# A pre-norm block of local attention and a product-key expert layer: keys projected in transposed form, and the weight loads cut into halves

## What was changed

- Keys come out of the projection already transposed: the weights are the stationary operand (128 x 128 blocks), the normalised tile moves. The `kt` steps (transposes) and the copy of the keys in natural form go. For a tile past the third this is 64 matmuls of 128 columns in place of 16 of 512 and 8 transposes; for the first three tiles, taken at once, 64 matmuls of 384 columns in place of 48 of 512 and 24 transposes.
- In the start, the three input tiles are normalised first, then come keys, queries, the products with the relative embedding, and the values of all three tiles; before, the values stood between the first score steps.
- Each weight matrix is loaded in two halves with a semaphore each, keys' weights first, then queries', values', output's, then the routing's with the expert keys between. In DRAM a half is laid out as 4 blocks of 128 rows of 1,024 f32, where before a row of one partition was 8,192 f32 without a gap. The load of the fourth input tile and of `shift` waits for the last of the routing weights that `s_wq[3]` stands for.

```diff
@@ -68,34 +68,34 @@
     def first_steps():
-        a = [("st", 2, 1, None), ("ln1", 2, 0, None), ("tx", 2, 0, "T0"), ("st", 0, 1, None),
-             ("ln1", 0, 0, None), ("q", 2, 0, "A0"), ("q", 2, 1, "A1"), ("tx", 0, 0, "T1"),
-             ("st", 1, 1, None), ("ln1", 1, 0, None), ("qt", 2, 0, "T0"), ("tx", 1, 0, "T1"),
-             ("qe", 2, 0, "A2"), ("qe", 2, 1, "A3"), ("qe", 2, 2, "A0"), ("qe", 2, 3, "A1"),
-             ("skew", 2, 0, None)]
+        a = []
         for j, t in enumerate((2, 0, 1)):
-            a += [("k", t, 0, f"A{(2 * j + 2) % 4}"), ("k", t, 1, f"A{(2 * j + 3) % 4}")]
-        a += [("kt", 2, 0, "T0"), ("kt", 0, 0, "T1"), ("kt", 1, 0, "T0")]
+            a += [("st", t, 1, None), ("ln1", t, 0, None), ("tx", t, 0, f"T{j % 2}")]
+        a += [("k", 2, j, f"A{j % 4}") for j in range(8)]
+        a += [("q", 2, 0, "A0"), ("q", 2, 1, "A1"), ("qt", 2, 0, "T1"),
+              ("qe", 2, 0, "A2"), ("qe", 2, 1, "A3"), ("qe", 2, 2, "A0"), ("qe", 2, 3, "A1"),
+              ("skew", 2, 0, None)]
+        nb = 2
+        for half in range(2):
+            for t in (2, 0, 1):
+                a.append(("v", t, half, f"A{nb % 4}"))
+                nb += 1
         for kind, t, i, bank in a:
             put(kind, t, i, bank)
     def tile_steps(t):
         a = []
-
-        late_v = {0: [(2, 0), (2, 1)], 1: [(0, 0)], 2: [(0, 1)], 3: [(1, 0)], 4: [(1, 1)]} if t == 2 else {}
         if t > 2:
             a += [(3, "st", 1, None), (2, "ln1", 0, None), (2, "tx", 0, "T0"),
                   (4, "q", 0, "A0"), (4, "q", 1, "A1"), (4, "k", 0, "A2"), (3, "qt", 0, "T1"),
                   (1.5, "qe", 0, "A0"), (1.5, "qe", 1, "A1"), (4, "k", 1, "A2"),
                   (1.5, "qe", 2, "A0"), (1.5, "qe", 3, "A1"), (2.5, "s1", 0, "A2"), (2.5, "s1", 1, "A3"),
-                  (4, "v", 0, "A0"), (2.5, "s1", 2, "A1"), (2.5, "s1", 3, "A2"), (3, "kt", 0, "T0"),
+                  (4, "v", 0, "A0"), (2.5, "s1", 2, "A1"), (2.5, "s1", 3, "A2"),
                   (2.5, "s2", 0, "A3"), (2.5, "s2", 1, "A0"), (4, "v", 1, "A1"), (2.5, "s2", 2, "A2"),
                   (2.5, "s2", 3, "A3")]
         for h in range(16):
             a.append((2, "sc", h, f"A{(h + 1) % 3}"))
-            for tv, half in late_v.get(h, []):
-                a.append((4, "v", (tv, half), "A3"))
             if h % 2 == 1:
                 p = h // 2
                 if p >= 1:
...
@@ -179,10 +176,8 @@
     xh = nc.dram_tensor("xh", [NT * 128, D], F32, kind="ExternalInput").ap()
-    wqkvd = nc.dram_tensor("wqkvd", [3, 128, 8 * D], F32, kind="ExternalInput").ap()
-    woutd = nc.dram_tensor("woutd", [128, 8 * D], F32, kind="ExternalInput").ap()
-    wqd = nc.dram_tensor("wqd", [2, 128, 8 * D], F32, kind="ExternalInput").ap()
-    keysd = nc.dram_tensor("keysd", [128, 16 * NKEYS], F32, kind="ExternalInput").ap()
+    wd = [nc.dram_tensor(f"wd{i}", [2, 4, 128, 1024], F32, kind="ExternalInput").ap() for i in range(6)]
+    keysd = nc.dram_tensor("keysd", [4, 128, 1024], F32, kind="ExternalInput").ap()
     relTd = nc.dram_tensor("relTd", [128, 65], F32, kind="ExternalInput").ap()
...
@@ -302,14 +297,14 @@
     rstd_count = {(s.i, s.t): 1 + n for n, s in enumerate(s for s in plan if s.kind == "st")}
+
     def nat_x(t):
         return ring[:, 3072 * t:3072 * t + 1024] if t < 2 else nat[:, 0:1024]
-    def nat_k(t):
-        return ring[:, 3072 * t + 2048:3072 * t + 3072] if t < 2 else nat[:, 1024:2048]
+    xT3 = ring[:, 6144:9216].rearrange("p (c s i) -> p c s i", s=3, i=128)
     def tb_x(t):
-        return ring[:, 3072 * t + 1024:3072 * t + 2048] if t < 2 else tb[:, :]
+        return xT3[:, :, t, :] if t <= 2 else tb.rearrange("p (c i) -> p c i", i=128)
     def slot(u):
         return ring[:, 2048 * (u % RING):2048 * (u % RING + 1)]
...
@@ -331,13 +326,17 @@
         e.dma_start(out=maskb[:, :], in_=maskd).then_inc(s_mask, 16)
         e.dma_start(out=iota8[:, :], in_=iotad).then_inc(s_iota, 16)
         for st in plan:
-            t = st.t
+            t, n = st.t, st.t - 2
             if st.kind == "x" and t + 1 < NT:
                 if t + 1 >= 5:
                     e.wait_ge(s_ost[(t + 1) % 3], 16 * ((t + 1 - 2) // 3))
                 else:
                     e.wait_ge(s_xln, 3)
+                if n == 0:
+
+                    e.wait_ge(s_wq[3], 16)
+                    e.dma_start(out=shift[:, :], in_=shiftd).then_inc(s_shift, 16)
                 e.dma_start(out=xtile(t + 1), in_=xh[128 * (t + 1):128 * (t + 2), :]
                             ).then_inc(s_x[(t + 1) % 3], 16)
             elif st.kind == "skew":
...
@@ -373,16 +371,25 @@
     def gps(e):
-        def load(w, src, s):
-            e.dma_start(out=w.rearrange("p (a o) -> p a o", o=2048),
-                        in_=src.rearrange("p (a o) -> p a o", o=2048)).then_inc(s, 16)
-
-        for i, s in enumerate((s_wqq, s_wk, s_wv)):
-            load(wqkv[i], wqkvd[i], s)
-        load(wout, woutd, s_wout)
-        load(wq[0], wqd[0], s_wq[0])
-        load(keys, keysd, s_keys)
-        load(wq[1], wqd[1], s_wq[1])
+        def load(w, src, half, s):
+            e.dma_start(out=w[:, 4096 * half:4096 * (half + 1)].rearrange("p (a o) -> p a o", o=1024),
+                        in_=src[half].rearrange("a p o -> p a o")).then_inc(s, 16)
+
+        def load_keys(half):
+            e.dma_start(out=keys[:, 2048 * half:2048 * (half + 1)].rearrange("p (a o) -> p a o", o=1024),
+                        in_=keysd[2 * half:2 * half + 2].rearrange("a p o -> p a o")
+                        ).then_inc(s_keys[half], 16)
+
+        for w, src, s in ((wqkv[1], wd[1], s_wk), (wqkv[0], wd[0], s_wqq), (wqkv[2], wd[2], s_wv),
+                          (wout, wd[3], s_wout)):
+            for half in range(2):
+                load(w, src, half, s[half])
+        load(wq[0], wd[4], 0, s_wq[0])
+        load_keys(0)
+        load(wq[0], wd[4], 1, s_wq[1])
+        load(wq[1], wd[5], 0, s_wq[2])
+        load_keys(1)
+        load(wq[1], wd[5], 1, s_wq[3])
         for u in range(NU):
             k, s = divmod(u, 64)
             for i, (h0, _) in enumerate(sel_parts(k)):
...
@@ -414,13 +421,15 @@
                                 in_=src[:, 128 * c:128 * (c + 1)], identity=identb)
             m.then_inc(s_full[st.bank], 1)
-        def project(st, x, w, o):
+        def project(st, x, w, half):
             take(st)
             for c in range(8):
-                m = e.matmul(PS[st.bank][:, :], x[:, 128 * c:128 * (c + 1)],
-                             w[:, 1024 * c + o:1024 * c + o + 512], start=(c == 0), stop=(c == 7))
+                m = e.matmul(PS[st.bank][:, :], x[:, c, :],
+                             w[:, 4096 * half + 512 * c:4096 * half + 512 * (c + 1)],
+                             start=(c == 0), stop=(c == 7))
             m.then_inc(s_full[st.bank], 1)
+        tb8 = tb.rearrange("p (c i) -> p c i", i=128)
         e.wait_ge(s_ident, 16)
         for st in plan:
             kind, t, i = st.kind, st.t, st.i
...
@@ -432,25 +441,37 @@
                 if i == 0:
                     free_after("tx", t, 0)
                 if n == 0:
-                    e.wait_ge(s_wqq, 16)
-                project(st, tb_x(t), wqkv[0], 512 * i)
+                    e.wait_ge(s_wqq[i], 16)
+                project(st, tb_x(t), wqkv[0], i)
             elif kind == "k":
-                if t <= 2:
-                    e.wait_ge(s_wk, 16)
-                    free_after("tx", t, 0)
-                project(st, tb_x(t), wqkv[1], 512 * i)
+
+                def key_chunk(out, x, j):
+                    o = 4096 * (j // 4) + 128 * (j % 4)
+                    for c in range(8):
+                        m = e.matmul(out, wqkv[1][:, o + 512 * c:o + 512 * c + 128], x[:, c, :],
+                                     start=(c == 0), stop=(c == 7))
+                    return m
+
+                if t == 2:
+                    if i == 0:
+                        for tt in range(3):
+                            free_after("tx", tt, 0)
+                    e.wait_ge(s_wk[i // 4], 16)
+                    take(st)
+                    m = key_chunk(PS[st.bank][:, 0:384], xT3.rearrange("p c s i -> p c (s i)"), i)
+                else:
+                    take(st)
+                    for j in range(4):
+                        m = key_chunk(PS[st.bank][:, 128 * j:128 * (j + 1)], tb_x(t), 4 * i + j)
+                m.then_inc(s_full[st.bank], 1)
             elif kind == "v":
                 if t <= 2:
-                    e.wait_ge(s_wv, 16)
-                project(st, tb_x(t), wqkv[2], 512 * i)
+                    e.wait_ge(s_wv[i], 16)
+                project(st, tb_x(t), wqkv[2], i)
             elif kind == "qt":
                 free_after("q", t, 0)
                 free_after("q", t, 1)
                 transposes(st, nat[:, 0:1024])
-            elif kind == "kt":
-                free_after("k", t, 0)
-                free_after("k", t, 1)
-                transposes(st, nat_k(t))
```

(70 more changed lines are left out.)

## The computation

```python
def attn(x):                       # L = 4096 tokens a sequence, 16 heads of 64
    q, k, v = split_heads(x @ w_qkv.T)
    rel_idx = clip(j - i, -64, 64) + 64
    scores = (q @ k.T + take_along_axis(q @ rel_emb.T, rel_idx)) / sqrt(64)
    scores = where((j > i) | (i - j >= 256), -inf, scores)
    return (softmax(scores) @ v) @ w_out.T

def ffn(x):                        # 8 heads, 256 keys a side, 65536 experts
    xn = rmsnorm(x)
    q = (xn @ w_q.T).reshape(b, t, 8, 2, 128)
    s1, i1 = top_k(q[..., 0, :] @ keys[:, :, 0].T, 8)
    s2, i2 = top_k(q[..., 1, :] @ keys[:, :, 1].T, 8)
    fs, fi = top_k(s1 + s2 (all 64 pairs), 8)        # expert numbers
    hidden = gelu(einsum(xn, expert_down[fi])) * relu(fs)
    return einsum(hidden, expert_up[fi])

x = x + attn(layernorm(x))
x = x + ffn(layernorm(x))
```

## Where the time went without the edit

| | us |
|---|---|
| median of 3 runs | 3440.45 (3440.13 to 3448.68) |
| the profiled execution, its own time | 3440.12 |
| its span, slowest core (all cores 3427.0 to 3438.6) | 3438.6 |
| TensorE matmul busy | 1777.6 (52%) |
| VectorE busy | 2102.5 (61%) |
| ScalarE busy | 855.2 (25%) |
| the expert gathers' share of the chain of waits | 51% |
| gathers' queue with the weights: bytes, share of 16 DMA engines | 550.57 MB, 98.2% |

### Its profile

One profiled execution on the slowest core, in us unless ns is written; L12 is line 12 of the kernel. 1 busy time (PEld: TensorE's weight loads), 2 busy tenths in 40 slices (PEclk: granted clock), 3 DMA queues, 4 the chain that ended last, 5 costly groups with the idle time before them and its releaser, 6 DMA issues.

```text
span 3438.6 us, 34049 instructions; the slowest of 8 cores (3427.0 to 3438.6 us)
## 1 busy us (share of the span) xinstructions
PE 1777.6 (52%) x9136; PEld 826.5 (24%) x9136; DVE 2102.5 (61%) x5191; ACT 855.2 (25%) x1423; POOL 1187.8 (35%) x1035
## 2 busy tenths in 40 slices
PE   2646454655546455464555555464554546556323
PEld 1322131322213132221322222132222213222000
DVE  0256657575675757567575666757566675756644
ACT  1223131321413133141312314132231313223000
POOL 0023333333333333333333333333343334333332
PEclk8676676777667676666767766676676767777655
DMA  9179999999999999999999999999999999999999
GB/s 172 46 125 169 172 172 169 171 169 174 170 168 177 168 175 171 174 169 170 174 170 174 169 176 169 169 174 170 172 170 173 172 169 173 169 171 170 172 169 159
DMA packets 155001, 572.96 MB, mean 167 GB/s; under 512 B 17472, under 2 KB 17856, under 8 KB 153920
## 3 DMA queue, kind: packets, MB, share of 16 engines
q0 software_dynamic: 148464, 550.57, 98.2%
q1 hardware_dynamic: 6352, 20.22, 1.7%
HBM read 1112.31 MB, written 8.91 MB: 326 GB/s over the span
## 4 chain that ended last, share of the span: by engine, by line
DMA 53%; PE 17%; issue 13%; DVE 10%; ACT 5%; POOL 1%; DVEq 0%; another core or an unknown queue 0%; ACTq 0%; POOLq 0%; SPq 0%
DMA ring<-expt,fi 51%; PE psA L420 6%; PE psU L605 6%; DVE ring L866 3%; DVE diagb L877 2%; POOL ring L394 1%; DMA xb<-xh 1%; ACT tb L633 1%; PE psT L413 1%; PE psA L523 1%; DMA skd<-expb 1%; PE psT L533 1%; ACT L691 1%; ACT r L702 1%; PE psA L503 1%
## 5 line engine op out<-in xcount | busy, mean ns | idle before, releaser
L394 POOL DMA_INDIRECT ring<-expt,fi x1024 | 1183.7, 1156 | 2231.3 <-PE psU L605 1915.0
L866 DVE SCALAR_TENSOR_TENSOR ring<-ring,xnb 128x1024 bf16<-128x1024 bf16 x1024 | 1247.0, 1224 | 1000.1 <-DMA ring<-expt,fi 998.6
L605 PE MATMUL psU<-ring,diagb 128*128 128x512 bf16 x2048 | 827.5, 517 | 951.1 <-DVE diagb L877 897.3
L605 PEld LDWEIGHTS psU<-ring,diagb 128*128 128x128 bf16 x2048 | 215.7, 121 | 1196.5 <-issue 1146.3
L716 ACT ACTIVATE hg<-hd 128x4 f32<-128x4 f32 (+1 forms) x259 | 53.7, 207 | 1386.3 <-DVE ring L866 1385.2
L877 DVE TENSOR_SCALAR diagb<-ident,hg,wall 128x128 bf16<-128x128 bf16 x1024 | 252.0, 321 | 12.4 <-ACT hg L716 12.4
L420 PE MATMUL psA<-wqkv,tb 128*128 128x512 bf16 x768 | 209.0, 423 | 12.1 <-ACT tb L633 9.9
L691 ACT ACTIVATE expb<-psA,nmax 128x384 bf16<-128x384 f32 x256 | 141.8, 581 | 229.1 <-DVE nmax L777 227.6
L777 DVE TENSOR_REDUCE nmax<-psA 128x1 f32<-128x384 f32 x256 | 137.7, 553 | 97.8 <-PE psA L523 97.8
L503 PE MATMUL psA<-kring,r 64*128 64x384 bf16 x256 | 105.0, 410 | 160.0 <-ACT expb L691 119.8
L716 ACT ACT_TABLE_LOAD x106 | 136.0, 1283 | 159.4 <-DVE ring L866 159.1
(11 more groups left out here) (85 smaller groups left out, 1893.5 us busy)
## 6 DMA issues: line engine op xcount, KB each, us to landing
ring<-expt,fi POOLq DMA_INDIRECT x1024, 14.9
xb<-xh SPq DMA_DIRECT2D x18, 512.0 KB, 9.9
out<-xb SPq DMA_DIRECT2D x15, 512.0 KB, 9.1
wqkv<-wqkvd POOLq DMA_DIRECT2D x3, 2048.0 KB, 32.4
wq<-wqd POOLq DMA_DIRECT2D x2, 2048.0 KB, 82.2
wout<-woutd POOLq DMA_DIRECT2D x1, 2048.0 KB, 58.9
keys<-keysd POOLq DMA_DIRECT2D x1, 1024.0 KB, 78.6
skr<-skd SPq DMA_DIRECT2D x2, 256.0 KB, 4.2
```

The costliest lines, as they stand in the source:

```text
L394: e.indirect_dma_start(out=slot(u), out_offset=None, in_=expt[:, :], in_offset=IndirectOffsetOnAxis(ap=fi32[:, c:c + 1], axis=0),).then_in ...
L605: m = e.matmul(psU[:, 512 * half:512 * (half + 1)], diagb[:, d:d + 128], slot(i)[:, 1024 + 512 * half:1024 + 512 * (half + 1)], start=(s = ...
L866: e.scalar_tensor_tensor(out=dn, in0=dn, scalar=1.0, in1=xnb[:, D * (k % 2):D * (k % 2 + 1)], op0=AO.mult, op1=AO.mult, accum_out=hd[:, c: ...
```

## A guess before measuring

The prediction took the body to be bound by its gathers, so only the start could pay: 40 us from earlier scores and 14 us from the values, 54 us, less 4 for late weights, giving 3390 us, 3376 to 3414.

## Timing with the edit

Faster: a run takes 1.2% less time than it did.

The changed kernel takes 3402.85 us (median of 4 runs, 3400.39 to 3403.97) against 3444.56 us (4 runs), a ratio of 0.9876, 95% interval 0.9854 to 0.9897. The profiled execution took 3400.39 us, its slowest core 3398.8 us, the others from 3387.1 us on. The prediction was 3390 us, 3376 to 3414.

A forecast was written before the change was run, and what follows sets the result against it.

The forecast's parts named there:

- turns: In the start, a tile's packets take turns with the weights' packets on a DMA engine: 1.3 us before, about 0.2 us after.
- The body is bound by its gathers, so only the start pays: From 400 to 1000 us the DMA engines are full at 171 GB/s, so the change pays only ahead of that.
- Scores 40 us earlier: In the start, tiles land by 15 us, the products' write ends near 55, scores start at about 62: 40 us less.
- Values out of the score steps, 14 us: In the start, the values leave the score steps: two of 3.6 us and four of 1.7 us, 14 us.
- 4 us off for weights that come late: Weights stay in flight until about 95 us, routing near 103 just clears them; 4 us taken off the 54 us sum.
- The first term: In the start, scores begin at about 62 us, which is 40 us less.
- the second: In the start, the values leave the score steps, 14 us.
- The keys of later tiles cost TensorE more: In later tiles, 64 passes of 128 columns take 8 us against 7.1 and a transpose step; counted as nothing, TensorE being idle 45%.
- the other side: Narrow key matmuls delay gathers 3 us in each of 15 tiles, small packets bring nothing: about 3472 us; chance of slower 0.04.

## Afterwards

### Why the prediction was right, and where its terms were off

**The main cause** of the 41.7 us is the size of the packets in which the weights are loaded. Taken alone, with every step as before and only the weights' rows in DRAM cut to 1,024 values, it gave a ratio of 0.9871 (0.9855 to 0.9888), as much as the whole change (0.9876, 0.9854 to 0.9897). The new steps with the old packets gave 0.9989 (0.9980 to 0.9999), 3 of 3450 us. With small packets the third input tile was used at 17 us and not at 50, and the write of the relative products took 8 us and not 32 (means of the cores).

**The mechanism** was forecast as turns: on each DMA engine a packet of the small transfers waits for a packet of the weights. The runs with three sizes show it. A tile of 512 KB is 128 packets, 8 for each of the 16 engines; the second and the third tile came 14.0 us apart beside packets of 16 KB, 8.5 us beside 8 KB, 3.8 us beside 2 KB, which is 1.75, 1.06 and 0.48 us a turn. From the outer two, 14 KB more cost 1.27 us, 0.09 us a KB; 8 KB would then give 1.02 us, measured 1.06. The packets' own times in the traces add up to the same: a packet of 16, 8 and 2 KB held its engine 1.60, 0.80 and 0.22 us, and a 4 KB packet of the tile beside it 0.22, 0.26 and 0.21 us, so one of each is 1.82, 1.06 and 0.43 us. The forecast's turns were too short: it had 1.3 us before and 0.2 us after, where 1.75 and 0.48 us were measured. It had divided by the mean packet of 13.5 KB, which 112 packets of 4 bytes pull down, and left out the tile's own packet. The Trainium skill ("DMA: Bandwidth & Descriptors", section "Queues, rings and completion order") says that each DMA engine goes round robin between the queue rows with work and drains a whole packet before it switches; by that rule the trace agrees. The rate of the transfers did not suffer: over the first 95 us it was 169 GB/s before and 173 GB/s after (the slowest core of each).

**The body is bound by its gathers, so only the start pays**: right. The DMA engines were full (1.03 busy at 171 GB/s from 400 to 1000 us) before and after, the first gather left 42.7 us earlier and the time fell by 41.7 us, and transposed keys in the later tiles alone changed the time by a ratio of 1.0001 (0.9991 to 1.0010).

**Scores 40 us earlier**: nearly. The forecast had tiles by 15 us, keys until 40, the products' write ended at 55 and scores at 62. Measured, mean of the cores: third tile used at 17.0 us, keys ended at 36 us, write ended at 54.5, scores at 64.6. That is 35.8 us less (100.4 - 64.6) where 40 was forecast. The step that was sized too short is the read-back from DRAM: it now runs beside the weights and takes 9.8 us, where it took 4.9 us behind them.

**Values out of the score steps, 14 us**: this term was wrong by half. The stretch from the first score to the transposes ahead of the output projection went from 39.2 to 32.5 us, 6.7 us. The values' own time did leave it, but so did the high clock. Before, the scores began at a granted clock of 0.50 (the 1.2 GHz level) after 30 us of idle time; with the long value matmuls among the first scores it rose to 1.00 (2.4 GHz), and two heads took 2.5 us. The window of 118 to 124 us in the kernel before, on core 1 (the clock is the third number from the end):

```profile
118.00:124.00 6.00, 5.91 (x47) 3.25 (x46) 1.11 (x2) 3.19 (x6) 0.00 (x0) 1.00 0.01 3
```

In the changed kernel TensorE ran the stretch at 0.50, two heads in 3.6 us. How much each part is worth is shown by the changed kernel with TensorE kept busy through the wait ahead of the scores: six of eight cores held the high clock and needed 25.1 us. Without the values and with the high clock the stretch is thus 14.1 us shorter, which is the forecast's 14; the low clock takes 7.4 us of it back. Putting the values back in the changed kernel cost 7.2 us in the stretch, at a clock of 0.85.

**4 us off for weights that come late**: this was not paid. From those transposes to the first gather it was 27.5 us before and 27.3 us after. The last weights ended at 101 us, 6 us later than before, but the routing's first projection, forecast near 103 us, starts at 112, when the DMA engines have run empty.

**The sum**: forecast 54 - 4 = 50 us, measured 35.8 + 6.7 + 0.2 = 42.7 us at the first gather. The first term was 4.2 us too large and the second 7.3, and the 4 us taken off were not needed; two of these misses cancel, which is luck, and 7.3 us are left. The time fell by 41.7 us (3444.56 to 3402.85; the forecast of 3390 had started from 3440.45), the mean span by 39.1 us; 3.6 us were lost between the first gather and the end. Their cause stays open. With the keys of the later tiles transposed the way from the first gather to the end took 3269.0 us in one kernel and 3274.7 to 3276.0 us in four others, with keys in natural form 3265.3 us in the kernel before and 3272.8 and 3274.0 us in two others; on one chip the two forms lie 0.7 to 1.3 us apart, on another 3.2 us, and whole executions of one kernel on one chip differ in their mean span by up to 9 us. So a cost of transposed keys of 1 to 3 us is neither shown nor excluded.

**The keys of later tiles cost TensorE more**: not so. The forecast set 8 us for 64 passes of 128 columns, all at the low clock, against 7.1 us and a transpose step, which by its own figure of 1.01 us for 8 passes is 8.1 us: by these numbers there was no extra cost either. Measured with the start left as it was, the transposed keys took 54.6 us in 14 tiles, 3.9 us a tile; the natural ones took 54.1 us, also 3.9 us a tile, and 8 transposes of 0.9 us in all behind them. Both are half of the forecast: a pass took 61 ns there, where the forecast had 126 ns from a row at the low clock. Counting nothing for it was right, for TensorE is not the bound there. The 3472 us that the forecast gave for the other side, late gathers and no gain by packets, is 3440 + 45 only if the 14 us of the values are taken off, which it did not say.

**What the new steps do beside small packets** was not foreseen: nothing that can be measured in the time. Keys before queries send the products' write 7.9 us later (46.5 against 38.6 us) and the scores with it; the shorter stretch gives 5.5 us back (38.0 against 32.5 us). Old steps with small packets even send their first gather 1.8 us earlier (122.6 against 124.4 us).

### What to carry to other kernels

Where a small transfer on the critical path runs beside a bulk load on another queue, look at the packets of the bulk load (bytes over packets in the DMA view) before touching the order of work: a small transfer pays a turn for each of its own packets, and a turn was here as long as the other queue's packet and its own together. Cutting the bulk load's rows to 2 KB costs a change of layout in DRAM; it brought the last input tile 32 us earlier and made a write 24 us shorter. A transfer that used to run behind the bulk load and now runs beside it gets slower: the read-back went from 4.9 to 9.8 us. And when work is moved off a chain, ask at which clock the rest will then run: matmuls that looked like a burden were also what brought TensorE to its high clock.

### What the runs showed of the hardware that was not expected

- In the score steps of the changed kernel TensorE kept the low clock through 32 us in which it was busy for 28.5 to 29 us with matmuls of 64 to 384 columns: at 0.50 on seven of eight cores, after 4.5 to 6.1 us of idle time, and at 0.53 on the eighth, after only 1.7 us. The same steps with large packets for the weights, after 10 to 16 us of idle time, ran at 0.50 on all eight. With the six value projections of 512 columns among them the clock rose (0.85), though 19 us of idle time stood ahead; with 32 matmuls of 512 columns directly ahead it stayed high on six cores and fell on two. Why on these two is not known. The Trainium skill ("TensorE: Matmul & The Clock Gate", section "What's actually happening") says that the throttled state is the default and that activity releases it; the value projections agree; the score steps, busy for 29 of 32 us at 0.50, do not.
- A load that converts f32 to bf16 keeps a row without a gap in one packet, 16 KB here: the 13.6 MB of weights and expert keys went in 896 packets of 8 and 16 KB, and cut to rows of 2 KB in 6656, with the transfers at 169 and 173 GB/s over the first 95 us.
